# A post-norm attention and feed-forward layer on eight cores: turning rows on TensorE, short sums inside longer jobs, and three moves through memory

### What does this kernel compute?

```python
# x: (2, 8192, 2048); 16 heads of 128; FFN width 5632
q, k, v = split(x @ w_qkv + b_qkv)
attn = softmax((q / sqrt(128)) @ k.T)              # over all 8192 keys
y = layernorm(x + (attn @ v) @ w_proj + b_proj)
quantize = lambda w: clip(round(w / (mean(abs(w)) + 1e-8)), -1, 1)
hidden = sigmoid(y @ quantize(w1).T) * (y @ quantize(w2).T)
out = layernorm(y + hidden @ quantize(w3).T)
```

### What does the change do?

(1) y's rows are turned over by PE (matmuls with a unit matrix) and copied out by ACT, 13 of 16 blocks among the projection jobs behind attention, 3 among the first feed-forward jobs; the second half's eight go through memory. (2) The sums `N`, `M`, `L` run in the middle of a projection job, in the bank which that job does not hold. `L` is four 32-row pieces. (3) The reciprocals are taken of a quarter as many elements, stored to memory and loaded to all partitions into `acc`. (4) For units 28 and 29 PE, not DVE, adds up the exponentials. (5) ACT alone copies `po` out. (6) x plus bias is made in memory (`xps`) ahead of time. (7) Loads of `gam` go to SyncE's queue. (8) The last three w3 chunks of the last quarter are run row block by row block, the end of the norm is split anew, and the last store is halved.

```diff
+        def pieces(x, u0, u1, t, items):
+            n = 16 if x[0] == "J" else self.cost(x)
+            if u0 == 0:
+                place(x, True)
+            y = None
+            if u0 < n // 2 <= u1:
+                if x in inner:
+                    y = inner[x]
+                elif due and due[0][0] <= t and due[0][1][0] != "R":
+                    y = due.pop(0)[1]
...
+                items.append((x, u0, n // 2))
+                place(y, False)
+                items.append((y, 0, 1))
...
-                def lsum(u, half):
-                    b = aux_free(("L", u, half))
-                    e.matmul(b, ones_f[:, 0:128], acc[u % 2][:, half * 512:(half + 1) * 512],
-                             start=True, stop=True).then_inc(s_L, 1)
+                def lsum(u):
+                    b = aux_free(("L", u, 0))
+                    e.wait_ge(d_acc, gathered(64 * u + 63))
+                    for j in range(4):
+                        mm = e.matmul(b[32 * j:32 * j + 32, 0:256], ones_f[:, 0:32],
+                                      acc[u % 2][:, j * 256:(j + 1) * 256],
+                                      start=True, stop=True, tile_position=(0, 32 * j))
+                    mm.then_inc(s_L, 1)
+                def rowsum(t):
+                    u, kc = t // 64, t % 64
+                    b = aux[P.aux[("R", u, 0)]]
+                    e.wait_ge(a_exp, t + 1)
+                    for j in range(4):
+                        mm = e.matmul(b[32 * j:32 * j + 32, 0:256], ones_bf[:, 0:32],
+                                      exs[t % NEX][:, j * 256:(j + 1) * 256],
+                                      start=(kc == 0), stop=(kc == 63), tile_position=(0, 32 * j))
+                    mm.then_inc(s_R, 1)
...
+                    if (t - LAGR) // 64 in NPS:
+                        rowsum(t - LAGR)
...
+                def turn_over(tb, half, px):
...
+                    y = yr[yr_of(tb)]
+                    for dc in range(8):
+                        mm = e.matmul(px[:, dc * 128:(dc + 1) * 128],
+                                      y[:, (half * 8 + dc) * 128:(half * 8 + dc + 1) * 128], ident[:],
+                                      start=True, stop=True)
+                    mm.then_inc(s_T, 1)
...
+                for tb in range(8):
+                    for hg in range(NHG - NEND, NHG):
+                        n = NFC + NB + 3 * NHG + hg
+                        if tb == 0:
+                            e.wait_ge(d_q, n + 1)
+                        for k in range(4):
+                            hc = hg * 4 + k
+                            mm = e.matmul(bank[tb], hid[hc][:, tb * 128:(tb + 1) * 128], ...)
+                    mm.then_inc(s_tb, 1)
...
-                        e.activation(osb[:, 0:512], po[:, 0:512], AF.Identity,
+                        e.activation(osb[:], po[:], AF.Identity,
                                      bias=zero1[:, 0:1]).then_inc(a_po, 1)
...
-                        e.reciprocal(rl[:], b).then_inc(d_ev, 1)
-                        e.tensor_tensor(osb[:, cs], osb[:, cs], rl[:], ALU.mult).then_inc(d_on, 1)
+                        e.reciprocal(rr[:], b[:, 0:256]).then_inc(d_ev, 1)
+                def multiply(u):
+                    e.wait_ge(m_rld, 16 * (u + 1))
+                    e.wait_ge(a_po, u + 1)
+                    e.tensor_tensor(osb[:], osb[:], acc[u % 2][:], ALU.mult).then_inc(d_on, 1)
...
-                def unload(u):
-                    e.tensor_copy(osb[:, 512:1024], po[:, 512:1024]).then_inc(d_po, 1)
...
+                def r_store(u):
+                    e.wait_ge(d_ev, P.free[P.sums(u)][1])
+                    e.dma_start(out=rscr[u].rearrange("(j f) -> j f", j=4), in_=rr[0:128:32, :]).then_inc(m_rst, 16)
+                def r_load(u):
+                    e.wait_ge(m_rst, 16 * (u + 1))
+                    e.dma_start(out=acc[u % 2][:], in_=rscr[u].partition_broadcast(128)).then_inc(m_rld, 16)
...
-                    e.dma_start(out=r1[b][:], in_=bpr[:, :]).then_inc(m_bp[b], 16)
+                    e.dma_start(out=r1[b][:], in_=xps[tb]).then_inc(m_rx[b], 16)
...
-                def x_add(tb):
-                    e.wait_ge(m_bp[b], rows(tb))
-                    e.dma_start(out=r1[b][:], in_=xr[tb], accum_op=ALU.add).then_inc(m_rx[b], 16)
...
-                    for dc in range(NCK):
-                        c = dc * 1024 + qt % 2 * 512
-                        e.dma_start(out=ybf[:, c:c + 512],
-                                    in_=ybscr[qt * 512:(qt + 1) * 512, dc * 128:(dc + 1) * 128],
-                                    transpose=True).then_inc(m_yb, 16)
+                def yr_load(tb):
+                    e.wait_ge(m_yc[tb % NR], rows(tb))
...
+                    e.dma_start(out=yr[yr_of(tb)][:], in_=ybscr[tb * 128:(tb + 1) * 128, :]) \
+                        .then_inc(m_yr[yr_of(tb)], 16)
```

More of the change, by code:

```diff
@@ L38 @@
 NQR = 6
+NPS = (28, 29)
+LAGR = 4
 LAG = 2
@@ L55, with yr_of @@
         KVL.append((UN[_u][0], _j, 64 * _u + 16 * _j, 64 * _u + 16 * _j + 15))
+TURN = {25: 0, 27: 1, 29: 2, 31: 3, 33: 4, 35: 5, 39: 6, 43: 7, 47: 8, 51: 9, 55: 10, 59: 11, 63: 12}
+NTP = len(TURN)
+def yr_of(tb):
+    return tb if tb < 6 else tb % 2 if tb < NTP else tb - NTP + 6
 def kv_of(t):
@@ L70 @@
 NB = 2 * JCK
+ON_ACT = (0, 2, 4, 5, 6)
+NEND = 3
 NHG = 11
@@ L76, with gathered @@
 G_END = [2 * JCK, 4 * JCK, 6 * JCK]
+def gathered(t):
+    return t + 1 - min(max(t + 1 - 64 * NPS[0], 0), 64 * len(NPS))
 class Plan:
@@ L91, in __init__ @@
                 jobs.append(("V", g, kg, 0))
+                jobs.append(("N", g, kg, 0))
                 jobs.append(("V", g, kg, 1))
-                jobs.append(("N", g, kg, 0))
                 jobs.append(("V", g, kg, 2))
@@ L100, in __init__ @@
         self.idx = {j: k for k, j in enumerate(jobs)}
-        self.units = [self.cost(j) for j in jobs]
+        self.n0 = self.idx[("C", 0, 15, 0)] + 1
+        main = [j for j in jobs if j[0] not in "NM"]
+        inner = {}
+        for g in range(NGR):
+            for kg in range(16):
+                inner[("V", g, kg, 1)] = ("N", g, kg, 0)
+                if kg >= OWN:
+                    inner[("V", g, kg, 3)] = ("M", g, kg, 0)
         cum = [0]
[L103 to L106, removed]
+        for j in main:
+            cum.append(cum[-1] + self.cost(j))
+        ends = [cum[main.index(("C", g, 15, 0)) + 1] for g in range(NGR)]
         def target(t):
@@ L122, in __init__, with place @@
         pjobs = [("J", tb, db) for tb in range(NA) for db in range(4)]
-        pp, pu, pdone = 0, 0, 0
-        self.start = []
-        self.steps = []
[L126 to L130, removed]
+        self.aux, self.before, self.end = {}, {}, {}
+        there, turn = [None, None], [1]
+        def place(x, long):
+            if long:
+                turn[0] = 1 - turn[0]
+            b = turn[0] if long else 1 - turn[0]
+            self.aux[x], self.before[x] = b, there[b]
+            there[b] = x
+        def pieces(x, u0, u1, t, items):
[8 more added lines that the diff above has]
+                    y = due.pop(0)[1]
+            if y is None:
+                items.append((x, u0, u1))
+            else:
+                items.append((x, u0, n // 2))
+                place(y, False)
+                items.append((y, 0, 1))
+                self.end[y] = t
+                if n // 2 < u1:
+                    items.append((x, n // 2, u1))
+            if u1 == n:
+                self.end[x] = t
+        self.prefix = []
+        mp = 0
+        while cum[mp] < ends[0]:
+            pieces(main[mp], 0, self.cost(main[mp]), -1, self.prefix)
+            mp += 1
+        pjobs = [("J", tb, db) for tb in range(NA) for db in range(4)]
+        up, done, pdone = 0, ends[0], 0
+        self.steps = []
         for t in range(NT):
@@ L133, in __init__ @@
             goal = target(t)
[L134 to L161, removed]
@@ L162, in __init__ @@
+            while mp < len(main) and done < goal:
+                n = min(self.cost(main[mp]) - up, goal - done)
+                pieces(main[mp], up, up + n, t, items)
                 up += n
                 done += n
-                if up == self.units[jp]:
-                    self.end[jobs[jp]] = t
-                    jp, up = jp + 1, 0
+                if up == self.cost(main[mp]):
+                    mp, up = mp + 1, 0
+            goal2 = min(16 * len(pjobs), 16 * len(pjobs) * (t - 1939) // 105)
@@ new lines, in __init__ @@
+            while mp == len(main) and pdone < goal2:
+                u0 = pdone % 16
+                n = min(16 - u0, goal2 - pdone)
+                pieces(pjobs[pdone // 16], u0, u0 + n, t, items)
+                pdone += n
+            while mp == len(main) and pdone % 16 == 0 and due and due[0][0] <= t:
+                x = due.pop(0)[1]
+                place(x, x[0] == "R")
+                items.append((x, 0, 1))
```

(157 more changed lines are left out.)

238 lines of the change are left out of this document (137 added, 101 removed).

### What does the profiler show before the change?

The page is one execution under the profiler, slowest core; times in us unless marked ns, Lnnn a source line. Parts: engine busy times, 40 slices in busy tenths (PEclk is TensorE's granted clock), DMA queues, the critical chain, the costliest instruction groups (busy, mean ns, idle before and its releaser), DMA issues.

```text
span 6440.7 us, 86016 instructions; the slowest of 8 cores (6401.4 to 6440.7 us)
## 1 busy us (share of the span) xinstructions
PE 5983.6 (93%) x27879; PEld 2751.5 (43%) x28444; DVE 3809.5 (59%) x3186; ACT 3606.6 (56%) x3702; POOL 508.3 (8%) x952
## 2 busy tenths in 40 slices
PE   8999999998999999999999997785899999999998
PEld 3444444443444444454455542332344444444443
DVE  0003777676777776788888888982343434444444
ACT  1324777776777776788788877761333322343322
POOL 1111000000000000110011000000000000000000
PEclk9999999999999999999999999998999999999999
DMA  9977545437455544676577637248644497664543
GB/s 161 179 144 145 114 102 115 101 87 136 105 110 109 101 98 97 126 153 133 104 141 149 138 75 160 61 120 192 200 148 157 151 158 233 216 229 150 174 159 137
DMA packets 290430, 896.96 MB, mean 139 GB/s; under 512 B 57552, under 2 KB 130256, under 8 KB 245968
## 3 DMA queue, kind: packets, MB, share of 16 engines
q0 software_dynamic: 136512, 641.79, 43.7%
q1 hardware_dynamic: 153488, 249.63, 14.8%
HBM read 959.48 MB, written 124.78 MB: 168 GB/s over the span
## 4 chain that ended last, share of the span: by engine, by line
PE 76%; DVE 6%; DMA 5%; issue 5%; SPq 3%; ACT 3%; POOL 0%; DVEq 0%; ACTq 0%; another core or an unknown queue 0%; POOLq 0%
PE pd L608 19%; PE pd L470 15%; PE pd L479 12%; PE pd L551 11%; PE pd L529 11%; PE pd L626 6%; DVE acc L920 4%; SPq L1221 3%; ACT exs L708 2%; DVE rl L880 1%; DMA wv<-wvt 1%; PE pd L517 1%; DMA ybscr<-r 1%; DMA gam<-w1t 1%; ACT vsb L662 1%
## 5 line engine op out<-in xcount | busy, mean ns | idle before, releaser
L920 DVE TENSOR_TENSOR acc<-acc,exs 128x1024 f32<-128x1024 f32 x2016 | 2469.1, 1225 | 840.0 <-ACT exs L708 764.5
L708 ACT ACTIVATE exs<-pd,negc 128x1024 bf16<-128x1024 f32 x2048 | 2262.8, 1113 | 930.2 <-PE pd L551 839.9
L551 PE MATMUL pd<-qr,kq 128*128 128x512 bf16 x4026 | 1214.8, 382 | 65.7 <-ACT exs L708 60.8
L529 PE MATMUL pd<-exs,vq 128*128 128x512 bf16 x3963 | 1202.6, 383 | 63.2 <-DVE osb L926 50.6
L608 PE MATMUL pd<-ybf,wqb 128*128 128x512 bf16 x5519 | 1209.9, 379 | 6.9 <-DVE r L894 0.9
L479 PE MATMUL pd<-wv,xg 128*128 128x512 bf16 (+1 forms) x5051 | 1045.3, 340 | 122.2 <-ACT vsb L662 57.7
L470 PE MATMUL pd<-xg,wk 128*128 128x512 bf16 x4012 | 1020.8, 381 | 46.7 <-DMA xg<-xb 17.1
L750 ACT ACTIVATE wqb<-wst,thr 128x2048 bf16<-128x2048 f32 x264 | 527.5, 1999 | 792.0 <-PE pd L626 338.8
L608 PEld LDWEIGHTS pd<-ybf,wqb 128*128 128x128 bf16 x5632 | 550.9, 98 | 665.7 <-issue 1.7
L956 DVE SCALAR_TENSOR_TENSOR wqb<-wst,thr,wqb 128x2048 bf16<-128x2048 f32 x264 | 612.4, 2347 | 373.8 <-ACT wqb L750 373.8
L479 PEld LDWEIGHTS pd<-wv,xg 128*128 128x128 bf16 x5120 | 497.8, 99 | 620.7 <-issue 185.0
(11 more groups left out here) (88 smaller groups left out, 2217.4 us busy)
## 6 DMA issues: line engine op xcount, KB each, us to landing
xg<-xb POOLq DMA_DIRECT2D x320, 512.0 KB, 13.8
wst<-w1t POOLq DMA_DIRECT2D x88, 1024.0 KB, 6.4
wst<-w2t POOLq DMA_DIRECT2D x88, 1024.0 KB, 7.1
wst<-w3t POOLq DMA_DIRECT2D x88, 1024.0 KB, 6.6
gam<-w1t POOLq DMA_DIRECT2D x88, 512.0 KB, 5.0
gam<-w2t POOLq DMA_DIRECT2D x88, 512.0 KB, 5.3
gam<-w3t POOLq DMA_DIRECT2D x88, 512.0 KB, 7.0
kq<-kscr SPq DMA_DIRECT2D x72, 512.0 KB, 6.9
```

The source lines that it names most:

```text
L529: mm = e.matmul(po[:, q2 * 512:(q2 + 1) * 512], v[:, kc % 16 * 128:(kc % 16 + 1) * 128], exs[t % NEX][:, q2 * 512:(q2 + 1) * 512], start=( ...
L551: mm = e.matmul(ps[t % 2][:, q2 * 512:(q2 + 1) * 512], kt[:, kc % 16 * 128:(kc % 16 + 1) * 128], qr[h % NQR][:, qp * 1024 + q2 * 512:qp * ...
L708: e.activation(exs[t % NEX][:], ps[t % 2][:], AF.Exp, bias=negc[:, h:h + 1]).then_inc(a_exp, 1)
L920: e.tensor_tensor(a[:], a[:], exs[t % NEX][:], ALU.add).then_inc(d_acc, 1)
```

### How fast was the old version?

| | before |
|---|---|
| time, median of 3 runs | 6445.32 us (6431.75 to 6889.1) |
| profiled execution: time / span of its slowest core | 6442.2 us / 6440.7 us |
| PE busy | 5983.6 us (93%) |
| DVE busy | 3809.5 us (59%) |
| ACT busy | 3606.6 us (56%) |
| chain that ended last | PE 76%, DVE 6%, DMA 5%, issue 5%, SPq 3%, ACT 3% |

### What was predicted before the run?

TensorE was taken as the bound, 5983.6 of 6440.7 us busy, 457 idle. The terms summed to about 195 us; a tenth taken off gave 6270 us, between 6195 and 6345.

### What happened to the run time?

The kernel now needs 3.5% less time.

| | before | changed |
|---|---|---|
| time | 6431.8 to 6480.5 us | 6220.9 to 6231.7 us |
| ratio, 95% interval | | 0.9651 (0.9589 to 0.9713) |
| profiled execution: time / span of its slowest core | 6442.2 / 6440.7 us | 6231.7 / 6229.8 us |
| PE busy | 5983.6 us (93%) | 5978.1 us (96%) |
| DVE busy | 3809.5 us | 3474.0 us |

A forecast was written before the change was run, and what follows sets the result against it.

The forecast's parts named there:

- Behind attention: Projection jobs after attention: some 75 of 90 us idle come back, less about 20 for turning matmuls on PE: 55.
- two holds on the ring of row buffers: Behind attention: accumulating load and transposing transfers keep PE waiting for VectorE's row adds, 86.6 us in eight waits.
- the 75 us that it expected: Behind attention: PE idle time won back, of some 90 us, by taking accumulating load and transposes off the row buffers.
- 70 for evictions and reciprocals: Projections: PE's waits for V's evictions (57.7 us) and reciprocals (35.6) mostly covered by half a job; 70 of 93 us.
- 25 for the po copy: PE's 50.6 us of waits for VectorE's half of the copy end, but ScalarE's copy doubles: 25 us gained.
- 20 for the sums: The shorter sums L save about 20 us more, if their four pieces overlap.
- 10 for units 28 and 29: Where VectorE was the limit: perhaps 10 us back, since PE's own sums eat the rest.
- The strongest way to the other side: Attention: VectorE waits in order for the reciprocal's memory trip, some 5 us per unit, 160 in all; time about 6430.
- The end: After PE stops at 6409.3 us the span runs 31 us longer; norms and stores mostly hide under matmuls: 15 to 20.

### Why the prediction came out right, and where it did not

**Main cause.** TensorE worked 93% of the span before and was the engine to relieve; the change cut its idle time from 457 us (some 31 of them, by estimate, records missing from the trace) to 252, and the time by 3.5%. The largest part lies in attention: 91.1 us as measured, 193.8 with one stall of 102.7 us taken off that the change brought in. The main cause is the place of the short sums: they run inside the projection jobs, with which they share two banks, and no longer between them. With the sums alone put back between the jobs the kernel took 6411 us instead of 6230, and PE's waits for ScalarE and VectorE in the projections and their sums, 131.6 us before and 16.4 in the changed kernel, came back to 133.7. The 181 us are not the share of the place in the gain, since the whole gain is 211 us and 73 of it lie behind attention. Two conditions belong to it, how long a sum holds its bank and VectorE's load. With the sums left inside the jobs, but the reciprocal taken four times before the bank is released, it took 6380 us; with the same extra work behind the release 6319. The effects are not additive, since a sum inside a job only helps if its bank is free again within the other half of that job.

**Behind attention: 55 us forecast, 73.2 found.** The mechanism was half right. The forecast named two holds on the ring of row buffers, the accumulating load of x and the transposing transfers on SyncE's queue. The first is borne out: with bias and x loaded in two transfers again this stretch grew from 167.7 to 208.1 us. The second is not: with the transposes back and all else kept it was 168.6 us. VectorE's row adds then cost PE 18.1 us of waits, about what the turning costs (18.2 us, forecast 20), so that the turning bought nothing measurable by itself. The other 33 us came back with neither of the two undone alone. The forecast came out low because it charged the turning in full: PE's idle time in this stretch fell by the 75 us that it expected, and its busy time stayed at 154.0 and 156.2 us with the turning in it, while the granted clock rose from 0.82 to 0.97.

**Attention and the jobs ahead of it: 125 us forecast (70 for evictions and reciprocals, 25 for the po copy, 20 for the sums, 10 for units 28 and 29), 215.9 found with the stall taken off** (193.8 + 22.1). This is the term that was mis-sized most. All waits of PE for ScalarE (ACT) and VectorE (DVE) in the projections and their short sums came to 131.6 us before, of which the forecast counted 93, and to 16.4 after: 115.2 instead of 70. The po copy gave 42.7 us of waits back (50.6 to 7.9). The sums L cost PE 65.3 us before and 19.6 after, 45.7 less:

```profile
L499 PE MATMUL pd<-acc,ones_f 128*128 128x512 f32 x128 | 65.3, 593 | 3.0 <-DVE acc L920 3.0
...
L571 PE MATMUL pd<-acc,ones_f 128*32 128x256 f32 x240 | 19.6, 399 | 3.0 <-DVE acc L1084 3.0
```

Added up, these three come to 204 of the 216 us. The step from 128 to four times 32 output rows is also in the Trainium skill, "TensorEngine Tiling (Array Packing)", When to Use Tiling: a free dimension of 32 on the stationary side gives fourfold column tiling; the trace shows 2.04 us a unit (32 units) becoming 0.65 (30 units), a factor of 3.1. Units 28 and 29 were sized about right. ACT's exponentials of these 128 steps (length, busy us and count, granted clock, DMA share, GB/s), before:

```profile
3899.00:4088.50 189.50, 139.63 (x129) 0.92 0.66 140
```

and changed, some 15 us less:

```profile
3815.80:3990.40 174.60, 142.04 (x129) 0.95 0.57 140
```

A wait can cost more than its own length: with the four reciprocals PE's idle time rose by 95 us, but the span of the slowest core by 146, since PE's busy time rose by 51 us as its granted clock went from 0.985 to 0.977.

**A term left out: 102.7 us of stall.** The forecast did not ask what the moved loads of `gam` would stand behind. At the head of attention ScalarE waits in order for such a load, and 16 copies of 1 MB had been put on the same queue within 10 us; they took 81.5 us to land in the median. With the copies spread over the first 376 steps, and x added to them later, the long wait went and the kernel took 6171 us, 59 less. That is not the whole 102.7 us, as another wait grew in its place (the next paragraph). The Trainium skill, "DMA: Bandwidth & Descriptors", Queues, rings and completion order, says that a DMA engine consumes the descriptors of one ring in ring order; the 102.7 us agree, but do not single this rule out: the DMA engines were 91% busy and more, and while ScalarE waited no load was issued on another queue that could be compared.

**The strongest way to the other side happened in part.** It was that VectorE waits in order for the reciprocal's way through memory, 5 us a unit, 160 us in all. The changed kernel shows VectorE waiting 64.4 us for it in 8 of 32 units, 27.1 at the longest. With the copies spread it is the next limit: 97.5 us on the slowest core and 50.3 on one that ended 66 us earlier. On the slowest core 59.0 of the 97.5 us fall into the 940 us in which x is added to the copies in memory; whether these transfers delay the way through memory was not tested.

**The end: 15 to 20 us forecast, 10.9 found.** The 31 us were read from where the chain leaves PE (6409.3), but PE worked on to 6414.9; there were 25.8 us to take from. Now ScalarE's five norms, 1.82 us each, follow one another. Another 13.6 us came from the feed-forward part, where PE's waits for VectorE's adds in the first half fell from 19.1 to 4.3 us, as one wait of 13.7 us went; the forecast had nothing on this.

So 6270 us was only 40 us from the 6230 measured by luck: two misses of about 100 us, attention too small (125 for 215.9) and the stall left out (102.7), nearly cancelled.

### What carries over to other kernels?

A short job in a rotation of two buffers costs its neighbours the release time of the buffer before it: run it inside a long job, and make what follows it shorter than the rest of that job. Before a load is moved to another queue, ask what large transfers are put on that queue just ahead of it, and which engine waits for the load in order. A sum of waits from a profile is not yet a time: it came out too small where the granted clock fell with the waits (95 us more idle time, 146 us more span), and too large where another wait took the place of the one that went (a stall of 102.7 us gone, 59 us gained).

### What did the runs show of the hardware?

A reciprocal on VectorE takes 3.35 us for 128x512 float32 elements, where a multiplication of that size takes 0.69. Sixteen copies of 1 MB within memory, issued within 9.6 us, made ScalarE wait 102.7 us for a later 512 KB load on the same queue. A trip of 4 KB to memory and back to 128 partitions (512 KB) took 33 and 42 us in two cases with the copies spread, though the load alone has a median of 5.2 us over the changed kernel. During the stall, from 594 to 697 us, PE stood nearly still, and its granted clock was 0.69 and 0.50 in stretches of 80 and 60 us (0.50 is the lower of its two levels, 1.2 of 2.4 GHz), and 0.97 in the 60 us behind it, when PE worked without a gap:

```profile
560.00:640.00 80.00, 29.01 (x125) 12.34 (x125) 18.80 (x16) 19.66 (x22) 0.00 (x0) 0.69 1.03 174
640.00:700.00 60.00, 0.89 (x3) 0.37 (x4) 0.86 (x1) 3.18 (x5) 0.00 (x0) 0.50 0.91 169
700.00:760.00 60.00, 60.00 (x274) 26.71 (x273) 40.24 (x35) 43.70 (x49) 3.03 (x6) 0.97 0.41 94
```
